# A vision-transformer block on one core: MLP two tiles behind the attention, value sums by accumulating transposes

### Which function is being tuned?

```python
xn = layer_norm(x, ln1_w, ln1_b)
q = elu(xn @ q_w.T + q_b) + 1.0        # (tokens, 16 heads, 16); k likewise, v without elu
kv = einsum('bhnd,bhne->bnde', k, v)
qkv = einsum('bhnd,bnde->bhne', q, kv)
qk = einsum('bhnd,bnd->bhn', q, k.sum(axis=1))
x = x + (qkv / qk[..., None]) @ o_w.T + o_b      # heads side by side again
x = x + gelu(layer_norm(x, ln2_w, ln2_b) @ fc_w.T + fc_b) @ proj_w.T + proj_b
h = h + x                                        # then LayerNorm, router, 16 experts, shared expert
```

### What was edited?

- The values' products of all 16 heads are now summed by PE: two products of 128x2048, laid out as 16 blocks of 128 columns (j), and for each half 16 transposes that accumulate in PSUM, so that the sum arrives already turned. DVE's own product and reduction for 7 heads, the two divisions and PE's separate transposes of `attn` go; instead DVE multiplies the 256 scores by the reciprocal sums first (`normalise`). The values keep their natural order (`[j, e]` and not `[e, j]`), so the weights are no longer permuted.
- The products go through three buffers: the two halves of `scratch` and a new one, `late`.
- In the turn of tile t PE now does the value sums and output projection of t-1, the MLP of t-2 and the embedding of t+3; the orders on ACT, DVE and POOL follow. The hardware loops over tiles become straight code.
- Seven blocks of the shared expert's hidden layer instead of nine run in the dense stage; 10 filler steps instead of 4 run ahead of the search, 6 instead of 5 beside each of its rounds, and 20 instead of 12 are held back for later.

```diff
-        EARLY = 9
+        EARLY = 7
-        BEFORE = 4
-        QUOTA = 5
+        BEFORE = 10
+        QUOTA = 6
 # VectorE
-            def v_product_pe(s, at):
-                n = H - HV
-                a = qkt[:, HV:, :].rearrange("p h j -> p j h").unsqueeze(3).to_broadcast([P, H, n, HD])
-                v = vx[s.par][:].rearrange("p e j -> p j e").unsqueeze(2).to_broadcast([P, H, n, HD])
...
+            def normalise(s, at):
+                ve.wait_ge(v_chain, at)
+                ve.tensor_tensor(qkt[:], qkt[:], rden[:].unsqueeze(2).to_broadcast([P, H, H]), ALU.mult).then_inc(v_chain, 1)
+            def v_product(s, g, dst, at):
+                ve.wait_ge(v_made, s.times(1, 1))
+                ve.wait_ge(v_chain, at)
+                a = qkt[:, g * HH:(g + 1) * HH, :].rearrange("p h j -> p j h").unsqueeze(3).to_broadcast([P, H, HH, HD])
+                v = vx[s.par][:].unsqueeze(2).to_broadcast([P, H, HH, HD])
+                ve.tensor_tensor(dst.rearrange("p (j h e) -> p j h e", j=H, h=HH), a, v, ALU.mult).then_inc(prod_made, 1)
...
+            def turn(t, blocks=()):
+                s = Step(0, t)
+                mine, other = prod[s.par], prod[1 - s.par]
+                ve.wait_ge(qk_made, t + 1)
+                qk_product(s, 1, mine)
+                product1 = after(1)(1)
+                if t >= 1:
+                    ve.wait_ge(num_done, 2 * t - 1)
+                qk_product(s, 0, other)
+                product0 = after(1)(1)
+                if t + 2 < TILES:
+                    a_moments(s.off(2), after(1))
+                if t >= 3:
+                    f_moments(s.off(-3), after(1))
+                qk_sum(s, 1, mine, product1)
+                after(1)
+                if t >= 1:
+                    c_moments(s.off(-1), after(1))
...
+                qk_sum(s, 0, other, product0)
...
+                normalise(s, after(1)(1))
+                scaled = after(1)(1)
+                v_product(s, 0, mine, scaled)
+                if t >= 1:
+                    ve.wait_ge(num_done, 2 * t)
+                v_product(s, 1, late[:], scaled)
+                if t + 1 < TILES:
+                    combine(s.off(1))
 # TensorE
             def sum_values(s):
-                pe.wait_ge(prod_made, s.times(1, 1))
-                n = (H - HV) * HD
-                for j in range(H):
-                    last = pe.matmul(ps_num, ident, prod_v[1][:, j * n:(j + 1) * n], start=(j == 0), stop=(j == H - 1))
-                last.then_inc(num_done, 1)
+                if s.n >= 1:
+                    pe.wait_ge(x2T_made, s.n)
+                for g, src in enumerate((prod[s.par], late)):
+                    pe.wait_ge(prod_made, s.times(2, g + 1))
+                    for j in range(H):
+                        last = pe.matmul(ps_at[:, g * P:(g + 1) * P], src[:, j * P:(j + 1) * P], ident,
+                                         is_transpose=True, start=(j == 0), stop=(j == H - 1))
+                    last.then_inc(num_done, 1)
...
+            def turn(t, blocks=()):
+                s = Step(0, t)
+                if t >= 1:
+                    sum_values(s.off(-1))
+                if t + 1 < TILES:
+                    project_v(s.off(1))
+                if t >= 1:
+                    project_attn(s.off(-1))
+                if t + 1 < TILES:
+                    project_qk(s.off(1))
+                if t >= 2:
+                    mlp(s.off(-2))
+                    project_mlp(s.off(-2))
+                if t >= 1:
+                    turn_x2(s.off(-1))
+                if t + 2 < TILES:
+                    turn_xh(s.off(2))
+                if t >= 3:
+                    turn_y(s.off(-3))
+                if t + 3 < TILES:
+                    embed(s.off(3))
+                early(*blocks)
```

More of the change, by code:

```diff
@@ L31 @@
 H, HD = 16, 16
-HV = 7
 HH = H // 2
@@ L121, in vit_tower @@
         ps_fc, ps_proj = (bank[5], bank[6]), bank[7]
-        ps_num = bank[0][:, D:D + (H - HV) * HD]
-        ps_xn, ps_y = bank[3][:, D:2 * D], bank[7][:, D:2 * D]
+        ps_at = bank[1][:, D:2 * D]
+        ps_xn, ps_y = bank[3][:, D:2 * D], bank[4][:, D:2 * D]
         ps_scoreT = (bank[4], bank[7], bank[1])
@@ L181, in vit_tower @@
         qk = [sb(f"qk{b}", [P, 2 * D]) for b in range(2)]
-        vx = [sb(f"vx{b}", [P, HD, H]) for b in range(2)]
+        vx = [sb(f"vx{b}", [P, H, HD]) for b in range(2)]
         hsh_s = sb("hsh_s", [P, TP])
@@ L185, in vit_tower @@
         prod = [scratch[:, g * HH * D:(g + 1) * HH * D] for g in range(2)]
-        prod_v = [scratch[:, 0:HV * D], scratch[:, HV * D:H * D]]
+        late = sb("late", [P, HH * D])
         qkt = sb("qkt", [P, H, H])
-        num = sb("num", [P, HV, HD])
         den = sb("den", [P, H])
         rden = sb("rden", [P, H])
-        attn = sb("attn", [P, D])
         yT = sb("yT", [P, KC, TP])
@@ L213, in vit_tower @@
         cgt = sb("cgt", [P, E])
-        onehot = [sb(f"onehot{b}", [P, TILES, 2, HC], BF16) for b in range(2)]
-        digits = sb("digits", [P, TILES, E, 4], BF16)
+        late16, n_hot, n_dig = late[:].bitcast(BF16), TILES * 2 * HC, TILES * E * 4
+        onehot = [late16[:, b * n_hot:(b + 1) * n_hot].rearrange("p (t e c) -> p t e c", e=2, c=HC) for b in range(2)]
+        digits = late16[:, 2 * n_hot:2 * n_hot + n_dig].rearrange("p (t e k) -> p t e k", e=E, k=4)
         slotf = sb("slotf", [HC, E, 4])
@@ L277, in vit_tower @@
         qk_done, v_done, neg_made, exp_made, v_made = sem("qk_done"), sem("v_done"), sem("neg_made"), sem("exp_made"), sem("v_made")
-        qk_made, attn_made = sem("qk_made"), sem("attn_made")
+        qk_made = sem("qk_made")
         prod_made, num_done = sem("prod_made"), sem("num_done")
-        attn_turned, attnT_made, o_done = sem("attn_turned"), sem("attnT_made"), sem("o_done")
+        attnT_made, o_done = sem("attnT_made"), sem("o_done")
         x1_made, c_stats, c_rstd, x2_made = sem("x1_made"), sem("c_stats"), sem("c_rstd"), sem("x2_made")
@@ L373, in _ @@
             load_gu(Step(0, 1), 1)
[L374 to L379, removed]
+            for t in range(5, TILES):
+                next_patch(Step(0, t))
+                if t >= 8:
+                    store_y(Step(0, t - 8))
+            for t in range(TILES - 8, TILES):
                 store_y(Step(0, t))
@@ L461, in sum_hx, with after @@
                 gp.tensor_tensor(hx[:], h_all[:, s.n, :], x_all[:, s.n, :], ALU.add).then_inc(hx_made, 1)
[L464 to L485, removed]
+            count = 0
+            def after(n):
+                nonlocal count
+                count += n
+                base = count - n
+                return lambda k: base + k
+            norm_a(Step(0, 0), after(6))
+            norm_a(Step(0, 1), after(6))
+            for t in range(TILES + 3):
+                s = Step(0, t)
+                if t + 2 < TILES:
+                    norm_a(s.off(2), after(6))
+                if t >= 3:
+                    norm_f(s.off(-3), after(3))
+                if 2 <= t < TILES + 2:
+                    sum_hx(s.off(-2))
+                if 1 <= t <= TILES:
+                    norm_c(s.off(-1), after(3))
             def gather(s, first):
@@ L515, in turn_rows @@
                     scatter(s.off(-1), k)
-            gp.wait_ge(num_done, TILES)
+            gp.wait_ge(num_done, 2 * TILES)
             gp.memset(eo_all, 0.0).then_inc(eo_cleared, 1)
@@ L596, in copy_v @@
                 act.wait_ge(v_done, s.times(1, 1))
-                act.activation(vx[s.par][:].rearrange("p e h -> p (e h)"), ps_v[:, 0:D], ACT.Copy).then_inc(v_made, 1)
+                act.activation(vx[s.par][:].rearrange("p j e -> p (j e)"), ps_v[:, 0:D], ACT.Copy).then_inc(v_made, 1)
             def turn_attn(s):
-                act.wait_ge(attn_turned, s.times(1, 1))
-                act.activation(attnT[:].rearrange("p k t -> p (k t)"), ps_tr[:, 0:D], ACT.Copy).then_inc(attnT_made, 1)
+                act.wait_ge(num_done, s.times(2, 2))
+                act.activation(attnT[:].rearrange("p k t -> p (k t)"), ps_at, ACT.Copy).then_inc(attnT_made, 1)
             def turn_x2(s):
@@ L640, in gelu_shared @@
                                ACT.Gelu).then_inc(sgel_made, 1)
-            def turn(s, older, prev, nxt, third, blocks=()):
-                if nxt:
+            copy_h(Step(0, 2))
+            def turn(t, blocks=()):
+                s = Step(0, t)
+                if t + 1 < TILES:
                     load_exp()
-                if prev:
+                if t >= 1:
                     turn_attn(s.off(-1))
-                if older:
-                    norm_f(s.off(-2), not isinstance(s.n, int) or s.n >= 4)
-                if nxt:
+                if t + 1 < TILES:
                     copy_v(s.off(1))
@@ L652, in turn @@
                     exp_qk(s.off(1))
-                if prev:
-                    norm_c(s.off(-1))
-                if older:
-                    turn_y(s.off(-2))
+                if t >= 2:
```

(213 more changed lines are left out.)

### What does the profiler show before the change?

How to read it: one execution, slowest core, us unless ns; L and a number is a source line. 1 busy time by engine, 2 the same in 40 slices (tenths; PEclk the granted TensorE clock), 3 DMA queues, 4 the chain that set the end, 5 groups by cost and what they waited for, 6 DMA issues and landing times.

```text
span 536.4 us, 10728 instructions
## 1 busy us (share of the span) xinstructions
PE 470.9 (88%) x3873; PEld 409.7 (76%) x3873; DVE 395.4 (74%) x694; ACT 228.5 (43%) x529; POOL 192.2 (36%) x252
## 2 busy tenths in 40 slices
PE   6968989889898986969998886999999999999990
PEld 3546867759577683959786675889999999999990
DVE  1398998989989898696227969768866777667730
ACT  1413463544545446121334300455556665566610
POOL 1313245363543634040210005128444453454242
PEclk9989999999999999788987999899999999999996
DMA  7855110100000000000000000697888898899521
GB/s 243 334 201 222 34 41 1 42 10 31 23 18 10 10 0 10 1 10 1 10 11 6 1 2 21 214 384 265 282 292 315 319 324 294 298 331 328 174 26 12
DMA packets 17344, 69.05 MB, mean 129 GB/s; under 512 B 4338, under 2 KB 10399, under 8 KB 12834
## 3 DMA queue, kind: packets, MB, share of 16 engines
q1 hardware_dynamic: 12130, 61.96, 31.0%
q0 software_dynamic: 4608, 5.41, 4.9%
q10 hardware_dynamic: 576, 1.29, 0.7%
HBM read 63.32 MB, written 5.33 MB: 128 GB/s over the span
## 4 chain that ended last, share of the span: by engine, by line
PE 62%; DVE 13%; POOL 6%; ACT 6%; issue 5%; DMA 3%; DVEq 0%; POOLq 0%; SPq 0%; ACTq 0%
PE bank L1446 16%; PE bank L1457 11%; PE bank L1231 7%; PE bank L1204 7%; PE bank L1217 6%; POOL tmp L423 3%; PE bank L1355 3%; PE bank L1243 3%; DMA wex_s<-in_wex 2%; DVE scratch L994 2%; PE bank L1158 2%; DVE wproj_s L977 2%; ACT L539 2%; PE bank L1193 1%; POOL rstd L425 1%
## 5 line engine op out<-in xcount | busy, mean ns | idle before, releaser
L423 POOL TENSOR_SCALAR tmp<-mv 128x1 f32<-128x1 f32 x30 | 34.0, 1134 | 164.7 <-DVE mv L792 164.7
L507 POOL DMA_INDIRECT out_rows<-scratch,slot_s x32 | 52.1, 1629 | 85.4 <-DMA out_rows<-scratch,slot_s 66.0
L1457 PE MATMUL bank<-scratch,wex_s 128*128 128x148 f32 x512 | 77.7, 295 | 0.5 <-DVE scratch L1086 0.5
L1457 PEld LDWEIGHTS bank<-scratch,wex_s 128*128 128x128 f32 x512 | 67.6, 190 | 1.0 <-DVE scratch L1086 1.0
L496 POOL DMA_INDIRECT xg<-token_rows,slot_g x32 | 40.1, 1253 | 75.2 <-issue 59.8
L736 ACT ACTIVATE scratch<-bank 128x296 f32<-128x296 f32 x64 | 26.6, 416 | 69.5 <-PE bank L1446 69.5
L1446 PE MATMUL bank<-scratch,wfc_s 128*128 128x148 f16 x512 | 52.8, 228 | 0.8 <-DVE wproj_s L977 0.8
L1446 PE MATMUL bank<-scratch,wsh_s 128*128 128x148 f16 x512 | 52.7, 227 | 0.0
L1446 PE MATMUL bank<-scratch,wproj_s 128*128 128x148 f16 x256 | 50.7, 227 | 0.0
L1086 DVE SCALAR_TENSOR_TENSOR scratch<-bank,scratch 128x296 f32<-128x296 f32 x64 | 29.5, 461 | 27.1 <-ACT scratch L736 26.9
L977 DVE SCALAR_TENSOR_TENSOR wproj_s<-wex_s,wfc_s 128x512 f16<-128x512 f32 x64 | 40.4, 683 | 11.2 <-ACT wfc_s L719 11.2
(11 more groups left out here) (164 smaller groups left out, 943.6 us busy)
## 6 DMA issues: line engine op xcount, KB each, us to landing
wex_s<-in_wex SPq DMA_DIRECT2D x16, 2048.0 KB
wex_s<-in_wex SPq DMA_DIRECT2D x16, 1024.0 KB, 8.5
patch_s<-in_patches SPq DMA_DIRECT2D x10, 384.0 KB
token_rows<-y_s SPq DMA_DIRECT2D x10, 128.0 KB, 1.7
out_rows<-h_all SPq DMA_DIRECT2D x5, 256.0 KB
wfc_s<-in_wfc SPq DMA_DIRECT2D x1, 1024.0 KB, 5.1
wproj_s<-in_wproj SPq DMA_DIRECT2D x1, 1024.0 KB, 7.3
wsh_s<-in_wsh SPq DMA_DIRECT2D x1, 1024.0 KB, 9.0
```

The costliest lines, as they stand in the source:

```text
L423: gp.tensor_scalar(tmp[:, k:k + 1], var, EPS, None, ALU.add).then_inc(p_chain, 1)
L507: gp.indirect_dma_start(out, bass.IndirectOffsetOnAxis(slot_s[b][:], 0), eo[b], None, compute_op=ALU.add).then_inc(scattered, 16)
L1457: last = pe.matmul(ps_down[k][:, 0:C], wex_s[s.par][:, lo:lo + P], hexT[:, m, :], start=(m == 0), stop=(m == MC - 1))
```

### How long did it take before?

| | |
|---|---|
| time, median of 3 (lowest, highest) | 536.86 us (535.07 to 537.45) |
| the profiled execution's own time | 538.24 us |
| its span in the trace | 536.4 us |
| busy: PE, DVE, ACT, POOL | 470.9, 395.4, 228.5, 192.2 us |
| mean granted PE clock, share of full speed | 0.957 |
| granted clock, 91 to 205 us and 205 to 285 us | 1.00; 0.85 to 0.88 |

### What did the forecast say?

PE was to set the pace of the dense stage at 20.6 us a tile, 2.1 less: 17 us over eight tiles, plus 2 us from the first two tiles and the drain; 536.9 - 19 gives 518 us, range 506 to 531.

### Faster or slower?

Change in run time: -6.1%.

| | before | after |
|---|---|---|
| time, median (lowest to highest) | 536.72 us (535.07 to 537.45) | 503.34 us (501.91 to 504.55) |
| ratio, 95% interval | | 0.9386 (0.9354 to 0.9417) |
| span of the profiled execution | 536.4 us | 502.8 us |

The answers to the earlier trace rows: windows of three tiles of the kernel after (93.28 to 150.20 us; stretch, length, busy PE, PEld, DVE, ACT, POOL, granted clock, DMA share, GB/s).

The account below looks back on a forecast made before the run.

Parts of the forecast that it names:

- No engine is full; the engines wait for each other within the tile.: Middle of the dense stage: PE busy 20.0 and DVE 21.1 us of a 22.73 us tile; DVE, PE, POOL, ACT wait mutually.
- DVE falls by 3.7 us because the old product read its values with a stride.: DVE, dense stage: loses 8.7 us, gains two products of 2.3 us each and 0.4 us of scaling, reaching 17.4 us a tile.
- 32 transposes at 0.12 us, PE 19.6 us, about 1 us of stalls, so 20.6 us a tile.: PE, dense stage: 3.9 us of transposes replace 3.92 us of matmuls; PE sets the pace, 2.1 us less a tile.
- 2.1 us on each of eight tiles, 17 us.: Dense stage: the gain of 2.1 us a tile, counted over eight tiles, saves 17 us.
- The start and the drain gain 2 us; the shifted filler blocks count nothing.: First two tiles, without MLP, and the fuller drain: 2 us more gained together; shifted filler blocks counted as nothing.
- Slower if a transpose costs 0.22 us, half of a pair's 0.44 us span.: PE's accumulating transposes: 7.0 us in all, PE 22.7 us plus stall, 545 us; chance of slower 0.07.
- About 527 us if the stride is not the cause.: DVE's value products: if the stride isn't why the old one was dear, DVE stays near 20.5 us; no separate chance.

### Why was the prediction right in kind and too small?

The main cause of the 33.4 us: PE hardly waits within a tile any more. A tile of the dense stage's middle went from 22.73 to 18.97 us. Of these 3.8 us, 2.6 are PE's waits, which fell from 2.7 to 0.1 us, and 1.2 its busy time, which fell from 20.0 to 18.9 us; PE is now busy 99% of the tile. Two things were needed.

The first is the order. With the MLP two tiles behind the attention, the second norm, the MLP and the value sums no longer stand in one loop. With the order alone undone the kernel took 530.0 us (20.4 us a tile), in the best form that I found 521.8 us (20.1 us a tile), so it is worth 18 to 27 us. Of the 18 us, 10 lie between tiles 1 and 7; among the rest is a wait of 5.7 us for a filler block that neither the kernel before nor the first of these two runs has, so for the last tiles the figure is less sure.

The second is the lighter attention, which brought DVE to 17.8 us a tile, below PE. With the values' old layout alone put back, two products of 3.6 instead of 2.3 us, the kernel took 523.6 us (21.2 us a tile), so 20 us hang on that. The two need not add up to 33, because a tile takes the longest of PE's work, DVE's work and the loop. No run put back alone the old split of the heads, PE's plain sums, the hardware loops or the embedding two tiles ahead, so what each of them is worth stays open. The loops cannot be much of it in the middle: of PE's 10.9 idle us in four tiles before, 10.6 were waits for ACT and DVE.

- *No engine is full; the engines wait for each other within the tile.* Right. With the order undone the chain runs through DVE, POOL and ACT as before, at 20.1 to 20.4 us a tile.
- *DVE falls by 3.7 us because the old product read its values with a stride.* Right: 2.29 us for each product (2.3 forecast), 3.65 with the stride back. DVE is busy 17.5 us a tile (17.4 forecast). In the kernel before, the stride showed as 4128 ns for 2304 elements beside 2016 ns for 1792, 1.79 against 1.13 ns an element, on one engine and type. The Trainium skill, in "SBUF — State Buffer", section "Door 1: The DMA port swizzle", states that accesses which leave a 16-byte line pay a penalty; at a stride of 64 bytes this agrees with 3.65 against 2.29 us.
- *32 transposes at 0.12 us, PE 19.6 us, about 1 us of stalls, so 20.6 us a tile.* This is the step that failed, by size: a tile takes 18.97 us. The largest part is the stalls, put at 1 us without a row for them; PE stood idle 0.12 us a tile. The transposes took 0.109 us each, 3.49 us in all instead of 3.9. The rest of PE's work came out 0.3 us shorter than its old busy time. Some of that was latency next to waits, which counts as busy: a pair of transposes behind a wait shows 0.44 us, in a row 0.22; that this is all of the 0.3 us is not shown. Eight tiles at 3.76 us instead of 2.1 make 30 us and not 17.
- *2.1 us on each of eight tiles, 17 us.* The eight steps from tile 1 to tile 9 gained 36.7 us: 25.0 on the first six, of which 2.7 come from an embedding that moved ahead of tile 1, and 11.7 on the last two. I had priced the last ones at the middle's rate. In the kernel before they took 24.9 and 27.4 us: around the second norm PE waited 1.6 and 2.2 us, then 3.0 and 0.9 us, though a filler block or two stood in the gap. In the MLP's first 32 matmuls behind these waits the granted clock was 0.54 and 0.59, near the lower of its two levels (1.2 GHz of 2.4), and they took 6.67 and 6.13 us instead of 3.57. After, the clock stays at 1.00 from tile 7 to tile 9, and they take 3.57 us.
- *The start and the drain gain 2 us; the shifted filler blocks count nothing.* The start gained 5.3 us, but from the last tile's attention to the end 8.4 us were given back. The fillers show in the chain of waits there: ten steps, 6.49 us together, ahead of the search instead of four, 3.60 us together. In every run with the new fillers, whatever its order, the search takes 26.3 to 26.6 us from its first to its last verdict, and 24.0 us in the kernel before. The new order also put the second half of tile 8's MLP there (3.46 us). No run undid the fillers' shift alone, and it took two blocks out of the dense stage, so what it costs on balance stays open.
- *Slower if a transpose costs 0.22 us, half of a pair's 0.44 us span.* It did not: in a row a pair takes 0.22 us of its 0.44, so a transpose 0.109.
- *About 527 us if the stride is not the cause.* It was the cause. By the rows DVE would then need 20.1 us a tile and not 20.5, but the price was about right for products that stay dear: with the stride put back alone the kernel took 523.6 us.
- *The third buffer* was not priced. With two buffers the kernel took 508.0 us, 4.7 us more; in the middle a tile still took 18.97 us.

The remaining rival for the order's worth was POOL: its first operation of a norm took 2.04 us when DVE ran a product, 0.22 us beside a reduction. With the MLP one tile behind, POOL freed and the gelu put first, a tile still took 20.13 us (521.8 us in all). Freeing POOL without moving the gelu took 549.0 us, since it delayed the next tile's norm, which stood ahead of the gelu on ACT.

### What carries over to other kernels?

When the two busiest engines are 88 and 93% busy and the chain hops between them and others, look for the loop: work of one tile that has to come back to the same engine before the next tile can start. A tile of slack in the loop made a tile's time the busiest engine's work alone here, and that work was 0.3 us less than the old busy time had it. Price the first and last tiles by themselves: there the work that fills the gaps ends, and here the waits were followed by a lower clock.

### What did the runs show of the hardware?

POOL's one-element operation against DVE's product, in the kernel before (start, duration):

```profile
113.07 2.04 POOL L423 TENSOR_SCALAR tmp<-mv 128x1 f32<-128x1 f32 x1 [2.74 <-DVE mv L792]
```

and in the kernel after, beside a reduction of DVE (2.25 us from 103.28 us):

```profile
105.17 0.22 POOL L420 TENSOR_SCALAR tmp<-mv 128x1 f32<-128x1 f32 x1
```

A DVE product of two SBUF operands (2.26 us from 112.76 us) held POOL's operation for 1.8 us, to 0.1 us behind its own end. The Trainium skill, "SBUF — State Buffer", section "SBUF: two separate sides", describes an exclusive lock between a DVE instruction with two SBUF inputs and a GpSimd instruction that reads SBUF; the trace agrees. A long row of float32 transposes that accumulate in PSUM ran at 0.109 us each, with the granted clock at 1.00. Where PE had waited 1.55 and 2.23 us with one pair of transposes between, in the kernel before, the next 32 matmuls took 6.67 us instead of 3.57, at a granted clock of 0.54; where it had waited 3.95 and 0.47 us, with the order undone, 6.37 us at 0.58.
